# A four-layer conditional residual kernel: W1's load on another queue, mask work moved on VectorE, one product split, stores shared with GpSimd

## The edit

Five things change. W1 is loaded by ScalarE's queue, ahead of that queue's small loads, and no longer by SyncE's. VectorE's first exponential (`exp_series`) is cut in two: its range reduction stays, its series comes after `add_eye`; the second one is cut alike, around `lora_masked`. The id and length masks, the casts for them and the scaling of D move from between `x1_low(4)` and `x1_low(7)` to after the low part of B2, and ScalarE's `lora_high` moves ahead of the absolute value and the sines of `trig_b`. The transposes of `("z", 1)` and their copy come later, `main2(3)` is issued in two halves around the first `turn_gated`, and two of the last tile's four first-half stores go to GpSimd's queue (SyncE and ScalarE keep one each).

```diff
@@ -358,6 +358,7 @@
         x3t_hi = sem("x3t_hi")
         out_ready = sem("out_ready")
         out_put = sem("out_put")
+        out_put_pool = [sem(f"out_put_pool{h}") for h in range(2)]
 
         block = ctx.enter_context(nc.Block())
         kern_rows = kern_dram.ap()
@@ -375,7 +376,6 @@
             def load_x(g):
                 sp.dma_start(x_sb[:, g, :], x[g * G0:(g + 1) * G0].rearrange("b c t -> (b c) t")).then_inc(x_in[g], 16)
 
-            sp.dma_start(w1_nat[:, :, :], W1.rearrange("(k p) i -> p k i", p=P)).then_inc(w1_in, 16)
             load_x(0)
 
 
@@ -418,12 +418,14 @@
 
             t = NT - 1
             sp.wait_ge(out_ready, NT)
-            for h in range(HT // 2):
+            for h in range(2, 3):
                 sp.dma_start(out_head(t, h, 0, T // 2), out_sb[h * NB:(h + 1) * NB, t, 0:T // 2]).then_inc(out_put, 16)
             sp.wait_ge(out_ready, NT + 1)
             for h in range(HT // 2):
                 sp.dma_start(out_head(t, h, T // 2, T), out_sb[h * NB:(h + 1) * NB, t, T // 2:T]).then_inc(out_put, 16)
-            sp.wait_ge(out_put, 16 * HT * (NT + 1))
+            sp.wait_ge(out_put, 16 * (HT * (NT + 1) - 2))
+            for h in range(2):
+                sp.wait_ge(out_put_pool[h], 16)
 
 
         @block.gpsimd
@@ -474,10 +476,16 @@
 
             link(nc.gpsimd.memset(zeros16[:, :], 0.0))
             pool.dma_start(kern_rows[:, T:], zeros16[:, :]).then_inc(zeros_put, 16)
+            t = NT - 1
+            pool.wait_ge(out_ready, NT)
+            for h in range(2):
+                pool.dma_start(out_head(t, h, 0, T // 2),
+                               out_sb[h * NB:(h + 1) * NB, t, 0:T // 2]).then_inc(out_put_pool[h], 16)
 
 
         @block.scalar
         def _(act):
+            act.dma_start(w1_nat[:, :, :], W1.rearrange("(k p) i -> p k i", p=P)).then_inc(w1_in, 16)
             act.dma_start(sX[:, 0:N], log_A_real).then_inc(s4_in, 16)
             act.dma_start(sX[:, N:N + 1], log_dt.rearrange("(h a) -> h a", a=1)).then_inc(s4_in, 16)
             act.dma_start(sAi[:, :], A_imag).then_inc(ai_in, 16)
@@ -531,23 +539,6 @@
 
             act.wait_ge(half_angle, 1)
             nc.scalar.activation(trig, half_arg, ACT.Sin).then_inc(half_trig, 1)
-            act.wait_ge(angle_ready, 1)
-            nc.scalar.activation(tab_abs, tab_th, ACT.Abs).then_inc(abs_ready, 1)
-            act.wait_ge(abs_ready, 1)
-
-            def cosine(rows, src, heads, out, l0, l1):
-
-                return nc.scalar.activation(out[rows, heads, :], tab_abs[src, :, l0:l1], ACT.Sin, bias=half_pi[src, :],
-                                            scale=-1.0).then_inc(trig_ready, 1)
-
-            def sine(rows, src, heads, out, l0, l1):
-                return nc.scalar.activation(out[rows, heads, :], tab_th[src, :, l0:l1], ACT.Sin).then_inc(trig_ready, 1)
-
-            HALVES = [(slice(0, N), slice(0, HH)), (slice(N, P), slice(HH, NH))]
-            for src, heads in HALVES:
-                cosine(slice(0, N), src, heads, trig_b, 0, LB)
-                sine(slice(N, P), src, heads, trig_b, 0, LB)
-
             def lora_high(i):
                 J = slice(2 * i, 2 * i + 2)
                 await_read(act, ("la", i))
@@ -558,6 +549,23 @@
 
             for i in range(NGA // 2):
                 lora_high(i)
+            act.wait_ge(angle_ready, 1)
+            nc.scalar.activation(tab_abs, tab_th, ACT.Abs).then_inc(abs_ready, 1)
+            act.wait_ge(abs_ready, 1)
+
+            def cosine(rows, src, heads, out, l0, l1):
+
+                return nc.scalar.activation(out[rows, heads, :], tab_abs[src, :, l0:l1], ACT.Sin, bias=half_pi[src, :],
+                                            scale=-1.0).then_inc(trig_ready, 1)
+
+            def sine(rows, src, heads, out, l0, l1):
+                return nc.scalar.activation(out[rows, heads, :], tab_th[src, :, l0:l1], ACT.Sin).then_inc(trig_ready, 1)
+
+            HALVES = [(slice(0, N), slice(0, HH)), (slice(N, P), slice(HH, NH))]
+            for src, heads in HALVES:
+                cosine(slice(0, N), src, heads, trig_b, 0, LB)
+                sine(slice(N, P), src, heads, trig_b, 0, LB)
+
             def wide_trig():
                 for src, heads in HALVES:
                     for rows in (slice(0, N), slice(N, P)):
@@ -640,7 +648,7 @@
                     act.dma_start(out_head(t, h, 0, T), out_sb[h * NB:(h + 1) * NB, t, :]).then_inc(out_put, 16)
             t = NT - 1
             act.wait_ge(out_ready, NT)
-            for h in range(HT // 2, HT):
+            for h in range(3, HT):
                 act.dma_start(out_head(t, h, 0, T // 2), out_sb[h * NB:(h + 1) * NB, t, 0:T // 2]).then_inc(out_put, 16)
             act.wait_ge(out_ready, NT + 1)
             for h in range(HT // 2, HT):
@@ -658,7 +666,7 @@
                 ins.then_inc(chain, 1)
                 dve.wait_ge(chain, count[0])
 
-            def exp_series(src, w, slot0, islot):
+            def exp_reduce(src, w, slot0, islot):
 
                 ki = small_i[:, islot, 0:w]
                 r, q = small[:, slot0, 0:w], small[:, slot0 + 1, 0:w]
@@ -666,6 +674,10 @@
                 link(V.scalar_tensor_tensor(r, ki, -LN2_HI, src, ALU.mult, ALU.add))
                 link(V.scalar_tensor_tensor(r, ki, -LN2_LO, r, ALU.mult, ALU.add))
                 link(V.tensor_scalar(q, r, 1.0 / math.factorial(EXP_TERMS), None, ALU.mult))
+
+            def exp_series(w, slot0):
+
+                r, q = small[:, slot0, 0:w], small[:, slot0 + 1, 0:w]
                 for n in range(EXP_TERMS - 1, 0, -1):
                     link(V.scalar_tensor_tensor(q, q, 1.0 / math.factorial(n), r, ALU.add, ALU.mult))
                 return q
@@ -738,11 +750,11 @@
 
 
             dve.wait_ge(s4_in, 16 * 2)
-            q = exp_series(sX[:, :], N + 1, 0, 0)
+            exp_reduce(sX[:, :], N + 1, 0, 0)
             dve.wait_ge(consts, 3)
             dve.wait_ge(w1_in, 16)
             add_eye(eye_added1)
-
+            q = exp_series(N + 1, 0)
             dve.wait_ge(w0_zeroed, 1)
             w0_blocks_of(0, 1)
             w0_blocks_of(1, 3)
@@ -771,21 +783,8 @@
             V.tensor_copy(zh[0:N], z0[0:N, :, 0:HH])
             V.tensor_copy(zh[N:P], z0[N:P, :, HH:NH]).then_inc(free_of(("z", 0)), 1)
             x1_low(4)
-            dve.wait_ge(ids_in, 16 * 2)
-            dve.wait_ge(steps_ready, 1)
-            link(V.tensor_copy(steps[:, :], steps_i))
-            for q in range(HT):
-                V.tensor_copy(ids[q * NB:(q + 1) * NB, :], ids_i[:, :]).then_inc(ids_ready, 1)
             x1_low(5)
-            dve.wait_ge(ids_ready, HT)
-            V.tensor_scalar(conv_mask[:, :], steps[:, :], ids[:, 1:2], 1.0 / WS, ALU.is_lt, ALU.mult)
-            link(V.tensor_scalar(lang_bias[:, :], steps[:, 0:E], ids[:, 0:1], 5.0, ALU.is_equal, ALU.mult))
             x1_low(6)
-            dve.wait_ge(d_in, 16 * 2)
-            for s in range(2):
-                rows = slice(s * KROW, s * KROW + LA)
-                V.tensor_scalar(D_row[rows, :], D_row[rows, :], ident[rows, rows.stop - 1:rows.stop], WS,
-                                ALU.mult, ALU.mult).then_inc(d_scaled, 1)
             x1_low(7)
             dve.wait_ge(z_ready, 2)
             ha, hc = half_arg[:, 0, :], half_arg[:, 1, :]
@@ -846,9 +845,10 @@
             def both(v):
                 return v.unsqueeze(1).to_broadcast([NH, 2, N])
 
-            q = exp_series(dre, N, 5, 0)
+            exp_reduce(dre, N, 5, 0)
             lora_masked(0)
             lora_masked(1)
+            q = exp_series(N, 5)
             p2 = exp_power(N, 0)
             em1, e1 = lane_of(7), lane_of(12)
             ar, ai = lane_of(13), lane_of(14)
@@ -899,8 +899,6 @@
             w2t_low(0)
             w2t_low(1)
             x2_low(6)
-            await_unit(dve, ("z", 1))
-            V.tensor_copy(zt[:, 2:4, :].rearrange("p a h -> p (a h)"), ps(("z", 1))[:, 0:2 * NH]).then_inc(free_of(("z", 1)), 1)
             dve.wait_ge(a2_hi, 1)
             V.scalar_tensor_tensor(awt[:, 1, :, 0:P], ps(("a2t", 0))[:, :].rearrange("p (k n) -> p k n", k=KC), WS,
                                    awt[:, 0, :, 0:P], ALU.mult, ALU.subtract).then_inc(free_of(("a2t", 0)), 1)
@@ -908,12 +906,27 @@
             V.scalar_tensor_tensor(awt[:, 1, :, P:AW], ps(("wrt", 0))[:, 0:KC * E].rearrange("p (k n) -> p k n", k=KC), WS,
                                    awt[:, 0, :, P:AW], ALU.mult, ALU.subtract).then_inc(free_of(("wrt", 0)), 1)
             x2_low(7)
+            await_unit(dve, ("z", 1))
+            V.tensor_copy(zt[:, 2:4, :].rearrange("p a h -> p (a h)"), ps(("z", 1))[:, 0:2 * NH]).then_inc(free_of(("z", 1)), 1)
             w2t_low(2)
             w2t_low(3)
             dve.wait_ge(b2_hi, 1)
             V.scalar_tensor_tensor(b2t[:, 1, :], ps(("b2t", 0))[:, :], WS, b2t[:, 0, :],
                                    ALU.mult, ALU.subtract).then_inc(free_of(("b2t", 0)), 1)
 
+            dve.wait_ge(ids_in, 16 * 2)
```

(36 more changed lines are left out.)

## What the kernel has to compute

```python
x = x + einsum('bct,bcd->bdt', x, W0[cond])                       # layer 0
x = x + (x @ W1.T + b1 + (x @ A1[slot]) @ B1[slot] * 2.0)         # layer 1: base and LoRA
logits = x @ Wr.T + 5.0 * one_hot(lang, 8)                        # layer 2: base and gated experts
gates = softmax over the top 2 of logits, scattered to 8 experts
x = x + (x @ W2.T + 2.0 * einsum('bter,bte,eor->bto', x @ A2, gates, B2))
K = 2 * Re(einsum('hn,hnl->hl', Cs, exp(dtA * arange(512))))      # layer 3: long convolution
mask = arange(512) < length
x = x + (causal_conv(x * mask, K) + x * mask * D) * mask
```

## Baseline

| what | value |
|---|---|
| time, median of 3 runs | 117.84 us (117.81 to 117.93) |
| the profiled execution: its own time | 118.64 us |
| its span in the trace | 116.8 us |
| TensorE busy | 105.2 us (90%) |
| VectorE busy | 80.8 us (69%) |
| ScalarE busy | 53.2 us (46%) |
| GpSimd busy | 18.2 us (16%) |
| chain that ended last | TensorE 44%, VectorE 38%, ScalarE 6%, DMA 4%, issue 4% |
| granted TensorE clock, mean | 0.985 of full speed |

### Its profile

The page is one execution under the profiler, slowest core; times in us unless marked ns, Lnnn a source line. Parts: engine busy times, 40 slices in busy tenths (PEclk is TensorE's granted clock), DMA queues, the critical chain, the costliest instruction groups (busy, mean ns, idle before and its releaser), DMA issues.

```text
span 116.8 us, 2828 instructions
## 1 busy us (share of the span) xinstructions
PE 105.2 (90%) x1083; PEld 64.0 (55%) x1083; DVE 80.8 (69%) x226; ACT 53.2 (46%) x94; POOL 18.2 (16%) x33
## 2 busy tenths in 40 slices
PE   2964999999999997997999999799999999999940
PEld 0324656654447645955599645354555546666740
DVE  5277889999999989899561599941225242877790
ACT  0031568679990693999099400114423222533200
POOL 6477787281000000000000000000000000000000
PEclk9999589999999999999999999999999999999999
DMA  0199988822399000000000000014999999998483
GB/s 6 50 399 269 299 242 218 254 45 65 88 359 132 6 0 0 3 0 6 0 0 0 6 0 3 0 19 90 283 367 349 348 350 349 348 350 294 136 241 115
DMA packets 23508, 17.77 MB, mean 152 GB/s; under 512 B 11532, under 2 KB 20160, under 8 KB 23496
## 3 DMA queue, kind: packets, MB, share of 16 engines
q1 hardware_dynamic: 22048, 15.85, 45.7%
q0 software_dynamic: 608, 1.20, 3.5%
q10 hardware_dynamic: 840, 0.56, 1.9%
HBM read 15.42 MB, written 2.18 MB: 151 GB/s over the span
## 4 chain that ended last, share of the span: by engine, by line
PE 44%; DVE 38%; ACT 6%; DMA 4%; issue 4%; SPq 0%
PE bank L1054 19%; PE bank L1191 10%; PE bank L1009 10%; PE bank L1029 5%; DMA slot_bc<-in_itok_B_dram 4%; ACT toep L570 3%; DVE x2t L812 2%; DVE toep L670 2%; DVE lb L804 2%; DVE la L799 2%; DVE toep L684 2%; DVE xt L736 2%; DVE ids L778 2%; DVE lora_h L842 1%; DVE arena L986 1%
## 5 line engine op out<-in xcount | busy, mean ns | idle before, releaser
L1054 PE MATMUL bank<-w2t,x2t 128*128 128x512 f16 x96 | 21.9, 379 | 0.0
L1054 PE MATMUL bank<-xt,w1t 128*128 128x512 f16 x96 | 21.4, 379 | 0.0
L1054 PEld LDWEIGHTS bank<-w2t,x2t 128*128 128x128 f16 x96 | 9.2, 98 | 10.8 <-ACT x_sb L621 0.3
L1054 PEld LDWEIGHTS bank<-xt,w1t 128*128 128x128 f16 x96 | 9.2, 98 | 10.5
L976 DVE TENSOR_TENSOR xt<-bank,xt 128x512 f16<-128x512 f32 x8 | 5.5, 691 | 13.3 <-ACT xt L626 13.3
L1191 PE MATMUL bank<-toep,xt 128*32 128x256 f16 (+3 forms) x408 | 14.4, 292 | 0.0
L1191 PEld LDWEIGHTS bank<-toep,xt 128*32 128x32 f16 x408 | 9.6, 97 | 4.7 <-issue 1.2
L626 ACT ACTIVATE xt<-bank 128x512 f16<-128x512 f32 x8 | 4.8, 595 | 11.4 <-PE bank L1009 11.4
L1029 PE MATMUL bank<-x_sb,w_diag 128*128 128x512 f32 x16 | 9.4, 684 | 0.0
L621 ACT ACTIVATE x_sb<-bank 128x512 f32<-128x512 f32 x8 | 4.8, 597 | 8.5 <-PE bank L1054 8.5
L456 POOL DMA_INDIRECT w_blocks<-in_L_cond_weights_dram,w_index x8 | 7.9, 983 | 3.7 <-issue 2.1
(11 more groups left out here) (157 smaller groups left out, 159.6 us busy)
## 6 DMA issues: line engine op xcount, KB each, us to landing
toep<-conv_kernels SPq DMA_DIRECT2D x8, 1024.0 KB, 12.3
arena<-in_L_cond_W_dram SPq DMA_DIRECT2D x2, 1024.0 KB, 6.2
x_sb<-in_x_dram SPq DMA_DIRECT2D x8, 256.0 KB, 3.7
out_dram<-arena SPq DMA_DIRECT2D x22, 64.0 KB, 2.1
arena<-in_L_cond_lora_As_dram SPq DMA_DIRECT2D x32, 32.0 KB, 1.9
out_dram<-arena ACTq DMA_DIRECT2D x6, 64.0 KB, 2.1
x_sb<-in_L_cond_A_dram SPq DMA_DIRECT2D x1, 256.0 KB
x_sb<-in_L_cond_B_dram SPq DMA_DIRECT2D x4, 64.0 KB, 5.2
```

Source lines behind the costliest of these rows:

```text
L1054: last = mm(dst, lhs(a), rhs(b), start=first and i == 0, stop=final and i == n - 1)
```

## Expected

TensorE, almost gapless from 10.4 us to the last convolution, was taken to set the end; 0.7 + 1.4 + 0.6 + 0.3 = 3.0 us, of which 2.8 kept, gave 115.0 us, range 113.8 to 116.6.

## Measured

The edit saved 1.6% of the run time.

The changed kernel takes 116.06 us (115.75 to 116.34, 6 runs), the one before 117.89 us in the same rounds (117.81 to 118.08): ratio 0.9844, 95% interval 0.9826 to 0.9861. That is 1.83 us less. The prediction was 115.0 us with a range of 113.8 to 116.6, so the time lies inside, 1.1 us above the centre.

A forecast was written before the change was run, and what follows sets the result against it.

The forecast's parts named there:

- The opening: Before TensorE's first transposes: W1 leaves earlier and six exponential steps follow the identity addition, starting TensorE earlier; counted 0.7 us.
- the cap: In layer 0: weights of groups 5 to 7, built at 19.02 us after gathers that get no faster, limit gain near 1 us.
- The prediction's way to a slower kernel: At the start: W1's traffic delays slot, cond and parameter loads by 2 us or more; about 118.3 us, slower chance 0.05.
- The two waits closed by freeing VectorE: TensorE's waits for lora_h (0.78 us) and an x2t low part (0.69 us) close as VectorE's casts move; 1.4 us.
- The casts: VectorE's int-to-float and id copies lose about 3 us; they fit its 3.7 us pause under the exponentials.
- The split product: Before the gated transposes: half a base product fills TensorE's 0.60 us gap; gain 0.6 us.
- The tail: At the end: SyncE's last two stores wait behind only one first-half store; saves about 0.3 us, unless GpSimd's stores land last.

## Review

### Why the prediction was right in its range and too low in its centre

**Main cause.** The kernel is 1.83 us faster because three waits of TensorE between its first layer 1 product and its last convolution are gone: 0.78 us for lora_h (layer 1's LoRA activations), 0.69 us for an x2t low part (the fp16 low part of layer 2's input, which frees a PSUM bank) and 0.60 us for the gated tile, 2.07 us together. The first closed because VectorE was freed of the mask work ahead of it, the second because TensorE asks for a PSUM bank later (the z transposes moved), the third because half a base product fills it. From the first layer 1 product to the start of the last convolution group TensorE took 83.20 us before (83.32 in a second profile) and 80.93 us after. With the masks put back alone it took 0.86 us more, with the z transposes put back 0.91, with the base product whole again 0.45: 2.2 of the 2.3 to 2.4 us that this stretch lost. That is more than the 1.83 us of the whole kernel; the opening and the last stores, where executions scatter, gave nothing that stands out and may have taken some back.

**The opening, forecast at 0.7 us: wrong, it brought nothing that can be measured.** This is the term that failed. The forecast was that an earlier W1, with the six-step exponential series moved behind the addition of the identity, starts TensorE earlier. With W1's load put back alone on SyncE's queue the kernel kept its time (ratio to before 0.9829, interval 0.9795 to 0.9862, against 0.9844 for the full change); the intervals leave room for 0.4 us at most. The first half of the step came true: the identity was added 0.76 us earlier. Only 0.19 us of that is W1's new queue; the rest is the moved series, which no run put back by itself. The failing step is the next one, "the gathers get no faster, which caps the gain near 1 us".

First, the cap was nearly zero. It was read from the start of VectorE's work on the weights of groups 5 to 7 at 19.02 us, and TensorE seemed to have slack there. But the profile shown of before had TensorE at half the clock (1.2 instead of 2.4 GHz) in the middle of layer 0 (granted 0.50 from 12 to 14 us, after it had stood idle 2.75 us ahead of W1's transposes), so it reached group 5 (the sixth of layer 0's eight groups, counted from 0) just when its weights were ready and showed no wait. Profiled again, the same kernel had the full clock there, after 2.55 us idle, and waited 0.93 us for these weights. In the five kernels with W1 first TensorE waited 0.73 to 1.38 us for them, 0.93 us in the changed one: an earlier TensorE only meets them sooner.

Second, the gathers did not stay where they were: they came later. With W1 first, the small load of the condition ids took 3.3 to 3.9 us to land, against 3.1 us with W1 on SyncE's queue. The gathers' indices come from it, and the last of the eight gathers was issued at 14.39 to 15.03 us instead of 13.93 or 13.94. In the changed kernel's trace the chain that ended last goes from that gather (issued at 14.49 us, landed 3.63 us later) over these weights to group 5's product. In the second profile of before, and in the kernels with W1 or with GpSimd's stores put back, it goes from an earlier gather, that of group 4, over VectorE's steps behind it. In seven of the eight traces the first layer 1 product starts 5.55 or 5.56 us after group 5's product, and that start moved between 24.64 and 26.16 us among the kernels with W1 first, around the 25.20 us with W1 put back. No run changed the gathers themselves, so that they set this start is read from the traces.

The early W1 also took back most of its lead on VectorE. The slot ids, issued at the same moment on another queue, reached VectorE at 7.34 us instead of 6.24, and the reduction of the exponential stands behind them. With W1 in its old place VectorE waited 1.32 us for it and still added the identity only 0.19 us later. The Trainium skill, "DMA: Bandwidth & Descriptors", section "Issuing engines are not separate DMA queues", says that transfers started by different engines run on the same 16 DMA engines and interleave; the 1.10 us by which the slot ids came later agree. The prediction's way to a slower kernel, W1's traffic holding up the id loads, thus came true in part.

**The two waits closed by freeing VectorE, forecast at 1.4 us: the size is right, the cause is right for one.** With the masks, casts and the scaling of D put back alone the wait for lora_h returned (0.76 us) and the kernel took 0.7 us more (ratio 0.9901). ScalarE's earlier lora_high copies and the moved exponential series stayed in, so they do not close this wait alone; whether it closes without them is not tested. The wait for the x2t low part did not return. It came back, 0.63 us, when the z transposes alone were put back ahead of those of A2 (ratio 0.9908, 0.75 us more). They write a PSUM bank that an x2t low part has to free; VectorE and TensorE had both moved forward, by 1.77 and 1.73 us, so freeing VectorE closed nothing there. That the 0.69 us went away as forecast is luck as far as the reason goes: the change happened to hold the move that did it. The prediction read "wait ended by VectorE" as "VectorE is too late", where "this bank is asked for too early" was as good a reading and the true one.

**The casts.** The prediction charged VectorE 3 us for the casts alone. At the new place they take 1.15 us (0.42 and 0.73) instead of 3.16 (1.27 and 1.89). At the old place they run beside two GpSimd products of 1.5 and 1.7 us, and when they were put back there they took 1.27 and 1.89 us again.

**The split product, forecast at 0.6 us: about 0.45.** With the product whole again TensorE waited 0.41 us, and the kernel took 0.45 us more by the ratios (0.9882 with an interval of 0.9844 to 0.9919, so the size is not secured). That the wait is no longer 0.60 us must come from other parts of the change, which moved VectorE and TensorE against each other; no run shows which.

**The tail, forecast at 0.3 us: the median fits, the gain is not shown.** Two of the last tile's stores on GpSimd's queue were to let SyncE's last two go out earlier. With GpSimd's stores given back the kernel took 0.3 us more (0.9870, 0.9842 to 0.9898, which overlaps with the changed kernel's 0.9826 to 0.9861), and SyncE's last stores went out 0.78 us after their data instead of 0.55. But in the two profiles of before they went out 0.46 and 1.02 us after their data, and from the start of the last convolution group to the end of the span the three traces without GpSimd's help took 7.9 to 8.5 us, the five with it 8.2 to 8.6. The stores also landed more slowly with three queues at work: SyncE's last pair took 1.8 to 2.2 us, against 1.7 to 1.9 with two. GpSimd's stores did not land last, as the prediction feared: by an estimate from their starts and times to landing they were there at about 113.0 us in the changed kernel, SyncE's last at about 113.7.

**The sum.** By the ratios the five put-backs (W1, masks, z transposes, base product, stores) cost -0.2, 0.7, 0.75, 0.45 and 0.3 us, 2.0 together against a measured 1.83, which leaves nothing clear of the scatter for the parts that no run undid. Without the opening the prediction's terms give 2.3 us and, from 117.89, 115.6 us; of the remaining 0.5 us the split product explains 0.15, and the rest is not separated from the scatter. That the span fell by exactly 2.8 us, the amount the prediction kept, is no confirmation: it compares an execution of before that was 0.8 us above its median with one of after that was 0.3 us below. Why that one execution took 0.8 us more is not settled; the low clock explains little of it, since the second profile of before, without it, starts its first layer 1 product only 0.25 us earlier.

### What to carry to other kernels

Before counting a gain ahead of a stage, look for the next input of that stage that does not move, and check that the profile shows its slack at the full clock: a low clock in one profile can hide a wait that is there in other executions. A wait that another engine ends can be closed from two sides, by making that engine earlier or by asking later; where the claim is on a PSUM bank, look at who asks and whether it could ask after other work. A large load moved to the front of one queue can delay small loads on another, and with them the chain that really sets the stage: here the ids, and through them the gathers.

### What was not expected of the hardware

VectorE's int-to-float cast of 128x512 took 1.27 us while GpSimd ran a product of two SBUF operands, and 0.42 us at a time when GpSimd was idle; four copies of 32x2 took 1.89 and 0.73 us. GpSimd's second product took 1.65 us beside the casts and 1.47 us without them. VectorE's subtractions of one PSUM and one SBUF operand in the same stretch kept 0.69 us. The Trainium skill, "SBUF — State Buffer", section "Who interferes with whom", says that copies and casts of VectorE in a mode that uses the port pair shared with GpSimd lock it for a whole instruction, and that the other engine waits. These durations agree with that; no run here took GpSimd's products away by themselves.

Run-to-run scatter was of the size of the smaller effects: executions of the changed kernel spread over 0.6 us, those of the variant with W1 put back over 1.1 us at a mean granted clock of 0.993 to 0.999.
